# Clip and gate products of an experts' choice moved to GpSimd, with another order on ScalarE and the loop prologue beside the last choice

## The diff under test

The clip of the logits (now in place), the sum of the two picks and the two products with the sigmoid go from VectorE to GpSimd. The sigmoid has two buffers. ScalarE takes the root of batch b+1 after the copies and the sigmoid of batch b. The turned gates share bank 1 with the turned rows. The last choice comes in the prologue of the loop: VectorE makes it behind the 8 value gates, and the prologue's q/k turns and stack turns come behind its value products. The lines that stand in the diff are shown but for declarations.

```diff
 def fills(kind, table):
-    return [j for s in range(SLOTS) for j in fill(kind, table, s)]
+    jobs = [j for s in range(SLOTS) for j in fill(kind, table, s)]
+    return sorted(jobs, key=lambda j: j[0] in ("QK", "ST")) if kind == PRO else jobs
...
-        sig, level = rows_view(go[:, 4:6]), rows_view(go[:, 6:8])
+        sig = [rows_view(go[:, 4 + 2 * i:6 + 2 * i]) for i in range(2)]
...
+        def turn_at(k, b):
+            return max(0, 2 * b - 1) if k == 1 else b
+
+        def gates_at(b):
+            return 2 * b + 2 if b < B - 1 else 2 * b + 1
...
@@ SyncE
-                sp.wait_ge(a_free[4], b + 1)
+                sp.wait_ge(a_free[1], gates_at(b) + 1)
...
-            store_gates(B - 1)
             sp.wait_ge(xs_out, 16 * B)
-            sp.wait_ge(gv_stored, 16 * B)
-            sp.wait_ge(go_stored, 16 * B)
...
             for half in range(2):
                 load_x(0, half)
+            sp.wait_ge(gv_stored, 16)
             load_gv(0, 0)
+            store_gates(B - 1)
+            sp.wait_ge(gv_stored, 16 * B)
+            sp.wait_ge(go_stored, 16 * B)
@@ GpSimd
+            def clip(b):
+                pool.wait_ge(sig_ready, b + 1)
+                nc.gpsimd.tensor_scalar(logit[b % 2], logit[b % 2], SIG_ONE, None, ALU.min).then_inc(clip_ready, 1)
+
+            def gates(b):
+                pool.wait_ge(chosen, b + 1)
+                nc.gpsimd.tensor_tensor(pick, pick, two, ALU.add).then_inc(gate_step, 1)
+                if b > 0:
+                    pool.wait_ge(gv_stored, 16 * b)
+                    pool.wait_ge(a_full[1], gates_at(b - 1) + 1)
+                pool.wait_ge(gate_step, b + 1)
+                nc.gpsimd.tensor_tensor(gv_out..., sig[b % 2]..., pick..., ALU.mult)
+                nc.gpsimd.tensor_tensor(go_out, sig[b % 2][:, :, H * E:], pick[:, :, H * E:], ALU.mult).then_inc(gates_ready, 1)
...
             for b in range(B):
                 split_x(b)
+                clip(b)
+                if b > 0:
+                    gates(b - 1)
                 if b in early:
                     early[b]()
...
             body(PRO, 0)
+            gates(B - 1)
@@ TensorE
             def turn_gates(b):
                 pe.wait_ge(gates_ready, b + 1)
-                if b > 0:
-                    pe.wait_ge(a_free[4], b)
+                pe.wait_ge(a_free[1], gates_at(b))
                 for t in range(TT):
-                    mm = nc.tensor.transpose(bank[4]...)
+                    mm = nc.tensor.transpose(bank[1]...)
...
-            turn_gates(B - 1)
...
                     if kind == PRO:
+                        turn_gates(B - 1)
                         heads_ready()
                         scores(0, 0, first=True)
@@ ScalarE
             def logits_out(b):
+                if b > 1:
+                    act.wait_ge(gates_ready, b - 1)
...
-                if b > 0:
-                    act.wait_ge(gates_ready, b)
-                nc.scalar.activation(sig, logit[b % 2], ACT.Sigmoid).then_inc(sig_ready, 1)
+                nc.scalar.activation(sig[b % 2], logit[b % 2], ACT.Sigmoid).then_inc(sig_ready, 1)
...
             for b in range(B):
+                turned_in(b)
+                logits_out(b)
                 if b + 1 < B:
                     roots(b + 1)
-                turned_in(b)
-                logits_out(b)
                 if b > 0:
                     gates_out(b - 1)
-            gates_out(B - 1)
...
                     if kind == PRO:
+                        gates_out(B - 1)
                         exps(0, 0)
@@ VectorE
             def choose(b):
...
-                made(nc.vector.tensor_scalar(level, logit[b % 2], SIG_ONE, None, ALU.min))
+                dve.wait_ge(clip_ready, b + 1)
                 for dst in (one, other):
...
+                    if b > 0 and dst is one:
+                        dve.wait_ge(gates_ready, b)
...
-                made(nc.vector.tensor_tensor(pick, pick, two, ALU.add))
-                dve.wait_ge(sig_ready, b + 1)
-                if b > 0:
-                    dve.wait_ge(gv_stored, 16 * b)
-                    dve.wait_ge(a_full[4], b)
-                nc.vector.tensor_tensor(gv_out..., sig..., pick..., ALU.mult)
-                nc.vector.tensor_tensor(go_out, sig[:, :, H * E:], pick[:, :, H * E:], ALU.mult).then_inc(gates_ready, 1)
+                last.then_inc(chosen, 1)
 
             norm_in(0)
-            for b in range(B):
-                if b + 1 < B:
-                    norm_in(b + 1)
+            for b in range(B - 1):
+                norm_in(b + 1)
                 choose(b)
...
+                if kind == PRO:
+                    for i in range(8):
+                        do(("V", i))
+                    choose(B - 1)
+                    for i in range(2):
+                        do(("QL", i))
+                    row_max(0, 0)
                     return
```

More of the change, by code:

```diff
@@ L258, in build @@
         root_ready = sem("root_ready")
-        a_full = [sem(f"a_full{i}") for i in range(5)]
-        a_free = [sem(f"a_free{i}") for i in range(5)]
+        a_full = [sem(f"a_full{i}") for i in range(4)]
+        a_free = [sem(f"a_free{i}") for i in range(4)]
+        clip_ready = sem("clip_ready")
+        chosen = sem("chosen")
+        gate_step = sem("gate_step")
         xh_ready = sem("xh_ready")
@@ L354, in _ @@
                     sp.wait_ge(xn_ready, b + 1)
-                    sp.wait_ge(a_full[1], b + 1)
                     load_x_rows(b + 2)
@@ L524, in split_x @@
                                         xx.bitcast(f32)[:, :, 0].rearrange("q h k c -> q k h c"), ALU.subtract).then_inc(xl_ready, 1)
+            def clip(b):
[8 more added lines that the diff above has]
+                pool.wait_ge(gate_step, b + 1)
+                nc.gpsimd.tensor_tensor(gv_out.rearrange("q p t n -> q t p n"), sig[b % 2][:, :, 0:H * E].rearrange("q t (p n) -> q t p n", p=HP),
+                                        pick[:, :, 0:H * E].rearrange("q t (p n) -> q t p n", p=HP), ALU.mult)
+                nc.gpsimd.tensor_tensor(go_out, sig[b % 2][:, :, H * E:], pick[:, :, H * E:], ALU.mult).then_inc(gates_ready, 1)
             early = {0: lambda: split_wq(0), 1: lambda: split_wv(0, 0), 2: lambda: split_wv(0, 1),
@@ L665, in turn_in @@
                     if b > 0:
-                        pe.wait_ge(a_free[k], b)
+                        pe.wait_ge(a_free[k], turn_at(k, b))
                     for t in range(TT):
@@ L672, in gate_logits @@
                 for k in range(KC):
-                    pe.wait_ge(a_free[k], b + 1)
+                    pe.wait_ge(a_free[k], turn_at(k, b) + 1)
                 for i in range(2):
@@ L683, in turn_gates @@
                 pe.wait_ge(gates_ready, b + 1)
-                if b > 0:
-                    pe.wait_ge(a_free[4], b)
+                pe.wait_ge(a_free[1], gates_at(b))
                 for t in range(TT):
-                    mm = nc.tensor.transpose(bank[4][:, t * NP:(t + 1) * NP], go_out[:, t, :], ident_sb[:])
-                mm.then_inc(a_full[4], 1)
+                    mm = nc.tensor.transpose(bank[1][:, t * NP:(t + 1) * NP], go_out[:, t, :], ident_sb[:])
+                mm.then_inc(a_full[1], 1)
             for b in range(B):
@@ L694, in _ @@
                     turn_gates(b - 1)
-            turn_gates(B - 1)
-            for free in a_free:
+            for free in a_free[2:4]:
                 pe.wait_ge(free, B)
@@ L893, in _ @@
             body(PRO, 0)
+            pe.wait_ge(a_free[0], B)
+            pe.wait_ge(a_free[1], 2 * B)
             body(FIRST, 0)
@@ L977, in turned_in @@
                 for k in range(KC):
-                    act.wait_ge(a_full[k], b + 1)
+                    act.wait_ge(a_full[k], turn_at(k, b) + 1)
                     nc.scalar.activation(y_sb[:, b, k, :], bank[k][:], ACT.Copy)
@@ L981, in turned_in @@
                     last.then_inc(a_free[k], 1)
-                act.wait_ge(a_free[1], b + 1)
+                act.wait_ge(a_free[1], turn_at(1, b) + 1)
                 nc.scalar.activation(primer[:, 1:2], ident_sb[0:1, 0:1], ACT.Copy).then_inc(xh_ready, 1)
             def logits_out(b):
+                if b > 1:
+                    act.wait_ge(gates_ready, b - 1)
                 for i in range(2):
@@ L989, in logits_out @@
                 act.wait_ge(a_free[3], b + 1)
-                if b > 0:
-                    act.wait_ge(gates_ready, b)
-                nc.scalar.activation(sig, logit[b % 2], ACT.Sigmoid).then_inc(sig_ready, 1)
+                nc.scalar.activation(sig[b % 2], logit[b % 2], ACT.Sigmoid).then_inc(sig_ready, 1)
             def gates_out(b):
-                act.wait_ge(a_full[4], b + 1)
+                act.wait_ge(a_full[1], gates_at(b) + 1)
                 if b > 0:
                     act.wait_ge(go_stored, 16 * b)
-                nc.scalar.activation(goT_out, bank[4][:], ACT.Copy).then_inc(a_free[4], 1)
```

(46 more changed lines are left out.)

## What the kernel has to compute

```python
xn = _layernorm(x, axis=-1)                      # x: 8 x 512 x 256, fp32
x = x + _L0_attn_ref(xn, WQ, WK, WV, WO) + _L0_ffn_ref(xn, ...)

def _gate(x, Wsel):                              # H, E, K = 16, 8, 2
    s = sigmoid(einsum('bsd,hed->bhse', x, Wsel))
    _, idx = jax.lax.top_k(s, K)
    mask = one_hot(idx, E, dtype=s.dtype).sum(-2)
    return s * mask

def _moe_attn(x, Wq, Wk, Wv, Wo, Wsel_v, Wsel_o):   # inside _L0_ffn_ref
    q, k = _rope(x @ Wq), _rope(x @ Wk)
    gv = _gate(x, Wsel_v)
    v = einsum('bsd,bhse,hedp->bhsp', x, gv, Wv)
    o = einsum('bhst,bhtp->bhsp', softmax(q @ k.T / sqrt(P)), v)
    go = _gate(x, Wsel_o)
    return einsum('bhsp,bhse,hepd->bsd', o, go, Wo)
```

## Baseline

| what | value |
|---|---|
| median of 3 runs | 3512.82 us |
| profiled execution, its own time | 3512.62 us |
| span of its profile | 3510.8 us |
| TensorE busy | 3296.6 us (94%) |
| VectorE, ScalarE, GpSimd busy | 2160.5, 1841.1, 1728.1 us |

### One profiled run, no edit

The page is one execution under the profiler, slowest core; times in us unless marked ns, Lnnn a source line. Parts: engine busy times, 40 slices in busy tenths (PEclk is TensorE's granted clock), DMA queues, the critical chain, the costliest instruction groups (busy, mean ns, idle before and its releaser), DMA issues.

```text
span 3510.8 us, 63063 instructions
## 1 busy us (share of the span) xinstructions
PE 3296.6 (94%) x18656; PEld 2453.1 (70%) x18656; DVE 2160.5 (62%) x3602; ACT 1841.1 (52%) x3906; POOL 1728.1 (49%) x1911
## 2 busy tenths in 40 slices
PE   2249999999999999999999999999999999998998
PEld 2237777777777777777777777777777777775765
DVE  6766666666666666666666666666666666664554
ACT  2225555555555556555555555555555555554121
POOL 2114456644664565554664466556545664552122
PEclk7669999999999999999999999999999999999999
DMA  3222233222322333223322332223222332223121
GB/s 100 83 78 63 73 83 87 70 65 74 87 74 72 74 89 86 68 65 88 86 65 66 90 85 74 68 71 93 74 68 63 89 86 73 74 62 90 48 72 48
DMA packets 88947, 265.57 MB, mean 76 GB/s; under 512 B 28240, under 2 KB 40784, under 8 KB 72272
## 3 DMA queue, kind: packets, MB, share of 16 engines
q1 hardware_dynamic: 88912, 265.15, 28.6%
HBM read 243.61 MB, written 21.50 MB: 76 GB/s over the span
## 4 chain that ended last, share of the span: by engine, by line
PE 93%; DVE 5%; issue 1%; ACT 1%; DMA 0%; POOL 0%; SPq 0%; POOLq 0%; DVEq 0%; ACTq 0%
PE bank L705 28%; PE bank L836 20%; PE bank L748 11%; PE bank L811 7%; PE bank L718 7%; PE bank L821 4%; PE bank L944 4%; PE bank L936 3%; PE bank L723 2%; PE bank L784 2%; PE bank L775 2%; PE bank L679 1%; PE bank L724 1%; PE bank L793 1%; DVE pt_e L1161 1%
## 5 line engine op out<-in xcount | busy, mean ns | idle before, releaser
L569 POOL TENSOR_TENSOR u_l<-uf,u_h 128x512 fp32r<-128x512 f32 x512 | 656.7, 1288 | 661.3 <-ACT u_h L1062 661.3
L1184 DVE TENSOR_REDUCE nmax<-bank 128x1 f32<-128x512 f32 (+3 forms) x1024 | 555.5, 584 | 399.1 <-PE bank L724 210.9
L705 PE MATMUL bank<-wv_h,xx 128*128 128x512 f32 x2048 | 743.3, 404 | 0.7 <-DVE q_l L1218 0.7
L1016 ACT ACTIVATE probs<-bank,nmax 128x512 f32<-128x512 f32 (+3 forms) x1024 | 590.7, 605 | 264.0 <-DVE nmax L1184 261.1
L1062 ACT ACTIVATE u_h<-uf 128x512 fp32r<-128x512 f32 x512 | 316.4, 629 | 531.2 <-DVE uf L1239 480.0
L1206 DVE TENSOR_TENSOR vm<-bank,gv 128x512 f32<-128x512 f32 x512 | 354.2, 692 | 346.7 <-PE bank L705 346.6
L705 PEld LDWEIGHTS bank<-wv_h,xx 128*128 128x128 f32 x2048 | 384.7, 188 | 125.5 <-issue 46.2
L748 PE MATMUL bank<-ident_sb,probs 128*128 128x128 f32 x3328 | 455.4, 274 | 0.9 <-ACT stackT L1050 0.9
L748 PEld LDWEIGHTS bank<-ident_sb,probs 128*128 128x128 f32 x3328 | 386.8, 141 | 64.2 <-issue 12.5
L1239 DVE TENSOR_TENSOR uf<-oo,go 128x512 f32<-128x512 f32 x512 | 414.8, 821 | 17.8 <-POOL u_l L569 8.5
L836 PE MATMUL bank<-u_h,wo_h 128*128 128x512 f32 x1024 | 414.8, 405 | 5.4 <-ACT u_h L1062 2.6
(11 more groups left out here) (141 smaller groups left out, 5010.7 us busy)
## 6 DMA issues: line engine op xcount, KB each, us to landing
go<-go_d SPq DMA_DIRECT2D x256, 512.0 KB, 6.1
xx<-xs_d SPq DMA_DIRECT2D x128, 512.0 KB, 3.3
pt_c<-in_x SPq DMA_DIRECT2D x16, 512.0 KB, 4.6
st<-in_wv SPq DMA_DIRECT2D x16, 512.0 KB, 6.9
xs_d<-xx SPq DMA_DIRECT2D x8, 1024.0 KB, 4.1
st<-in_wo SPq DMA_DIRECT2D x16, 512.0 KB, 7.3
a_d<-a_out SPq DMA_DIRECT2D x128, 32.0 KB
uf<-a_d SPq DMA_DIRECT2D x16, 256.0 KB
```

The source lines that it names most:

```text
L569: nc.gpsimd.tensor_tensor(u_l[:, e % 2], uf[:, e % 2], u_h.bitcast(f32)[:, e % 2], ALU.subtract).then_inc(ul_done, 1)
L705: last = nc.tensor.matmul(out, lhs, rhs, start=n == 1, stop=n == 3 * len(chunks))
L1016: nc.scalar.activation(probs[:, s % 2, j, 0:w], sbank[j][:, 0:w], ACT.Exp, bias=nmax[:, 2 * s + j:2 * s + j + 1], **kw).then_inc(exp_done, 1)
L1184: nc.vector.tensor_reduce(nmax[:, 2 * s + j:2 * s + j + 1], sbank[j][:, 0:w], AX.X, ALU.max, negate=True).then_inc(nmax_ready, 1)
```

## Expected

VectorE's first-stage chain, 27.8 us a round, was to fall to 20.3, bounded by a 20 us cycle through GpSimd. 45 + 4 - 6 = 43, less 2 for loads, gives about 41 us: 3471 us, range 3460 to 3485.

## Measured

New time over old: 0.9977, so close to no change.

The changed kernel takes 3505.0 us, against 3512.8 us before: a ratio of 0.9977, with a 95% interval of 0.9968 to 0.9985. It is 0.2% faster, where 41 us (1.2%) had been forecast. One of its 13 executions showed a mean granted clock of 0.832, where the others show 0.972, took 3814.0 us and is left out of the ratio.

What follows compares the result with a forecast made beforehand.

Steps and rivals of the forecast that it cites:

- The copies and logits would leave the chain: First stage: the new order lets ScalarE's copies and the logits run beside VectorE's choice of the batch before.
- A round would take 20.3 us: First stage, clip to clip: 20.3 us in place of 27.8, giving back 45 us over six rounds.
- a cycle through GpSimd of 20 us: GpSimd's sum, products 5 us, clip up to 2.4; turning, copying 4; logits 5.25; logit copy, sigmoid 3: 20 us a round.
- 0.3 us on GpSimd holding VectorE up: First stage: a round taken as 20.3 us, above the 20 us cycle, as GpSimd may hold up VectorE's scalar operations.
- its sum: Whole kernel: 45 + 4 - 6 = 43 us, less 2 for loads behind the last gate store: about 41 us gained.
- The first choice would start 6 us later: Start of the first stage: some 6 us lost, as the root for batch 1 now stands behind the sigmoid.
- The last choice in the prologue would give nothing or a few us: Loop prologue: projection waits about 8 us, not 24.3, but last choice and gates, about 20 us, stretch the prologue about equally.
- 2 us gained there: Seventh choice to first scores: choice 3.8 us shorter (4 in the sum), less 2 for loads behind the last gate store.
- The strongest way to the other side: GpSimd far slower over products and clip, say 16 us: round 29 us, kernel 3523 us; chance of slower 0.02.
- a forecast of up to 2.4: First stage, cycle through GpSimd: its clip of the logits takes up to 2.4 us.
- scalar operations alone: First stage: only VectorE's scalar operations were named as what GpSimd may hold up, within the 20.3 us round.

## Review

### Why the forecast had the direction and missed the size

The main cause of the outcome: in the first stage (the eight rounds of normalization and choice ahead of the loop) the work moved to GpSimd holds VectorE up, and VectorE is the engine that bounds this stage. There VectorE's operations with two inputs in SBUF, and its scalar operations (one tensor with a number or one value per row), ended only after the two-input GpSimd instruction in whose course they began, whatever their own length: in one round three that take 0.17, 0.16 and 0.16 us by themselves took 1.33, 0.94 and 1.19. With all moved work put back on VectorE and the rest of the change kept, the kernel takes 3490.9 us; with the work on GpSimd it takes 3505.0 us. The move itself costs 14 us. The gain that is left comes from ScalarE's new order: with the last choice put back in its old place too, the kernel still takes 3491.0 us, 22.7 us under the kernel before in the same session.

- **The copies and logits would leave the chain.** Right but for one round. VectorE works through the stretch of the six rounds and waits only for roots, 6.2 us in all; 4.8 of these fall in the third round, where a store of rows came late and held the copies, the logits and the root. This part was read from program order: the copies of batch b stood behind a root whose variance came after the choice.
- **A round would take 20.3 us.** This is the step that failed. It took 25.5 us, which over six rounds is 31 us, of a forecast that was off by 34. The forecast took a cycle through GpSimd of 20 us as the bound and put 0.3 us on GpSimd holding VectorE up. That cycle never bound: VectorE never waited for the clip. The hold was the cost. The normalization takes 4.6 us beside an idle GpSimd, about 7 us beside sum and products (155.22 to 162.24), and about 11 us when a weight split follows them (73.22 to 84.03). With clip, sum and products cut to short instructions, and all waits kept, a round takes 21.9 us and the kernel 3474.3 us. That this is near the forecast of 3471 does not confirm its sum: the rounds there take 19.2 us without a weight split and 22.2 to 26.1 with one.
- **The splits were left out of the sum.** GpSimd's splits of the weights were in the program before, mostly run while VectorE waited for logits, and lengthened its clip by 0.4 to 1.0 us in three rounds. Once VectorE no longer waits, they fall on it. Of the 31 us that the six rounds took over the forecast, 27 stand in the first four (25.4 to 28.6 us each), which have the four splits and the late store; the last two, with neither, took 21.7 and 22.6. The moved work takes part in that, as it puts the splits behind the products and so beside the normalization. Making the splits during the choice and not during the normalization took 9.8 us off the changed kernel, some of it from the store that had waited behind them.
- **The first choice would start 6 us later.** It started 7.7 us later (24.40 to 32.11). Right in kind and 1.7 us short: the root of batch 1 stands behind the sigmoid, and GpSimd's first split held the normalization up besides (3.88 us for scalings that take 1.38 by themselves).
- **The last choice in the prologue would give nothing or a few us.** Right for the placement: with the moved work on VectorE, putting the choice back ahead of the prologue changed 3490.9 to 3491.0 us. But the two last sets of gates, on GpSimd at 5.0 us each in place of 2.5 on VectorE, stood in the open. From the seventh choice to the first scores the changed kernel needs 64.6 us, the kernel before 63.0. The forecast had 2 us gained there.
- **The strongest way to the other side** was a GpSimd much slower than its subtraction showed. It was not slower by much: the sum took 2.34 us, the products 1.26, the clip 2.9 for a forecast of up to 2.4. The danger lay not in how long its work takes, but in whom it stops.

Before the change there was little overlap to read, since VectorE mostly stood still while GpSimd worked. But the trace had it in two places. VectorE's clip took 1.20 us (at 51.45) and 1.68 us (at 79.25) beside the end of a weight split, and 0.70 us by itself (at 23.67). And late in the stage a two-input operation of the choice met GpSimd's subtraction (timeline of the kernel before):

```profile
196.83 2.35 POOL L523 TENSOR_TENSOR xx<-y_sb,xx 128x1024 fp32r<-128x1024 f32 x1 [8.48 <-ACT primer L983]
197.57 2.68 DVE L1161 TENSOR_TENSOR pt_e<-pt_e,best 128x1024 f32<-128x1024 f32 x1
```

It took 2.68 us in place of 1.23 and ended 1.07 us after the subtraction. The forecast spoke of scalar operations alone.

The wait for the end of the other engine's instruction is what the Trainium skill states in "SBUF — State Buffer", section "Who interferes with whom": the shared port pair is taken for a whole instruction, by whichever engine issues first, and a VectorE instruction with two SBUF inputs contends with a GpSimd instruction that reads SBUF. The traces agree for GpSimd's two-input instructions, by the ends that fall 0.02 to 0.03 us apart. For GpSimd's clip, which reads SBUF too, they do not: two-input operations of VectorE took 0.16 us in the middle of it (at 105.53 and 105.73), and the measurement decides; only a scalar operation waited for the clip's end (0.72 us at 105.93). The same section says that a reduction of VectorE never contends on trn2; the trace agrees, with 1.22 us whether GpSimd works or not.

### What to carry to other kernels

Before you move work from VectorE to GpSimd, list which VectorE instructions will run beside it: if they are scalar operations, or have two inputs in SBUF while the GpSimd instruction has two inputs as well, count GpSimd's time on VectorE's path, rounded up to whole instructions. Put GpSimd's long instructions beside reductions or idle time, never beside a run of tiny dependent operations, each of which can wait out one long instruction. And when a change takes a wait out of the bounding engine, ask what other engines did during that wait.

### What the runs showed of the hardware

- A VectorE operation on 4 elements per partition took 0.17 us alone and up to 2.06 us beside GpSimd (L1164 in the changed kernel, beside a 2.12 us instruction). The hold is counted as busy time: VectorE's busy time rose by 6.3 us with 32 instructions fewer.
- The hold goes both ways: GpSimd's 2.36 us subtraction took 2.94 us when it came upon a VectorE operation.
- Reductions (1.22 us), reciprocals (0.18 us) and the statistics (0.41 us each) kept their times beside GpSimd. Scalar operations, which read one tensor too, did not (0.17 to 1.33 us).
- GpSimd's one-input clip (2.76 us on 128x1024) held scalar operations of VectorE to its end, but not two-input ones: these took 0.16 us in the middle of it.
